# Two feed-forward tiles ahead of the last decoded weight piece, and one wait on another engine

**Profiler page.** How to read it: one execution, slowest core, us unless ns; L and a number is a source line. 1 busy time by engine, 2 the same in 40 slices (tenths; PEclk the granted TensorE clock), 3 DMA queues, 4 the chain that set the end, 5 groups by cost and what they waited for, 6 DMA issues and landing times. The chain is left out here.

```text
span 1239.6 us, 21038 instructions
## 1 busy us (share of the span) xinstructions
PE 1174.7 (95%) x6434; PEld 982.1 (79%) x6434; DVE 976.3 (79%) x2082; ACT 960.1 (77%) x2036; POOL 929.4 (75%) x941
## 2 busy tenths in 40 slices
PE   6999899869999999999999999999999999878898
PEld 4778688657888888888888888888888888756788
DVE  6777312267999999999999999998998999688755
ACT  3788522248999999999999999999999999856422
POOL 1544422369999999999999999999999999735311
PEclk9999999978999999999999999999999999988879
DMA  6444200103011010110101101011010100001001
GB/s 215 160 172 160 103 1 1 30 1 99 9 44 35 18 52 5 48 35 18 51 2 52 34 19 44 9 52 35 18 40 13 52 22 18 18 1 61 1 18 51
DMA packets 56205, 56.36 MB, mean 45 GB/s; under 512 B 2976, under 2 KB 44320, under 8 KB 56096
## 3 DMA queue, kind: packets, MB, share of 16 engines
q1 hardware_dynamic: 55280, 54.42, 13.6%
q10 hardware_dynamic: 816, 0.60, 0.2%
HBM read 36.14 MB, written 18.87 MB: 44 GB/s over the span
## 5 line engine op out<-in xcount | busy, mean ns | idle before, releaser
L1108 POOL TENSOR_TENSOR a_g<-a_g,a_e 128x128 f32<-128x128 f32 (+7 forms) x256 | 361.6, 1428 | 5.3 <-ACT a_e L975 2.7
L1171 DVE CUSTOM_DVE_ANT_0 a_e<-a_scores,a_g 128x128 f32<-128x128 f32 (+7 forms) x256 | 189.8, 755 | 27.0 <-issue 13.3
L1200 DVE SCALAR_TENSOR_TENSOR a_rot_b<-a_bank,a_bias,a_sin 64x512 f32<-64x512 f32 x256 | 192.1, 750 | 3.7
L975 ACT ACTIVATE a_e<-a_e,a_nmax 128x128 f32<-128x128 f32 (+7 forms) x256 | 192.1, 778 | 0.0
L984 ACT ACTIVATE a_e<-a_g 128x128 f32<-128x128 f32 (+7 forms) x256 | 176.2, 688 | 13.1 <-POOL a_g L1108 12.8
L1337 PE MATMUL a_bank<-ident,a_g 128*128 128x128 f32 x1152 | 170.0, 275 | 10.1 <-DVE a_z_lo L1240 2.7
L966 ACT ACTIVATE a_g<-a_scores 128x128 f32<-128x128 f32 (+7 forms) x256 | 162.6, 650 | 17.3 <-PE a_scores L80 13.7
L1123 POOL TENSOR_TENSOR a_rot_a<-a_rot_a,a_rot_b 128x512 f32<-128x512 f32 x128 | 164.9, 1288 | 12.0 <-DVE a_rot_b L1200 11.9
L1337 PEld LDWEIGHTS a_bank<-ident,a_g 128*128 128x128 f32 x1152 | 136.3, 141 | 24.3 <-POOL a_g L1108 6.6
L1254 DVE SCALAR_TENSOR_TENSOR acc<-a_bank,a_rec,acc 128x256 f32<-128x256 f32 x256 | 106.5, 477 | 28.7 <-PE a_bank L1380 28.7
L78 PE MATMUL a_bank<-xt_hi,a_w_hi 128*128 128x512 f32 x256 | 108.3, 423 | 8.6 <-DVE a_rot_b L1200 5.0
(11 more groups left out here) (246 smaller groups left out, 3371.5 us busy)
## 6 DMA issues: line engine op xcount, KB each, us to landing
v_scr<-f_v_out SPq DMA_DIRECT2D x64, 256.0 KB, 2.4
a_v<-v_scr SPq DMA_DIRECT2D x32, 512.0 KB, 4.5
a_raw<-in_w_qkv SPq DMA_DIRECT2D x16, 385.5 KB, 3.2
acc<-in_x SPq DMA_DIRECT2D x4, 512.0 KB, 8.5
a_raw_o<-in_w_o SPq DMA_DIRECT2D x16, 128.0 KB, 2.0
out<-acc SPq DMA_DIRECT2D x8, 256.0 KB, 2.2
f_raw_v<-in_w_qkv SPq DMA_DIRECT2D x3, 518.0 KB, 4.6
f_idx<-in_idx SPq DMA_DIRECT2D x2, 688.0 KB, 10.9
```

What stands on the lines that cost most here:

```text
L975: act.activation(r, r, ACT.Exp, bias=nmax[:, w.batch, t:t + 1], scale=1.0).then_inc(exp_done, 1)
L1108: pool.tensor_tensor(a, a, e[:, t % 4, 0:(t + 1) * P], ALU.mult).then_inc(mult_done, 1)
L1171: dve.tensor_tensor_reduce(e[:, j % 4, 0:(j + 1) * P], scores[j % 2][:, score_columns(j)], g[:, j % 4, 0:(j + 1) * P], SCALE, 0.0, ALU.mul ...
L1200: last = dve.scalar_tensor_tensor(out=rot_b[b:b + 64, m % 2, :], in0=ps[a:a + 64, :], scalar=bias[a:a + 64, mat:mat + 1], in1=sin[a:a + 64 ...
```

**Timings so far.**

| | before |
|---|---|
| median of 3 runs | 1240.28 us |
| the profiled execution's own time | 1241.3 us |
| its span in the profile | 1239.6 us |
| TensorE busy (PE) | 1174.7 us, 95% |
| VectorE busy (DVE) | 976.3 us, 79% |
| ScalarE busy (ACT) | 960.1 us, 77% |
| GpSimd busy (POOL) | 929.4 us, 75% |
| granted TensorE clock, mean | 0.969 |

**Task.**

```python
xn = _layernorm(x)
w  = lut[idx]                        # three matrices: gate, up (688 x 256), down (256 x 688)
h  = silu(xn @ w_gate.T) * (xn @ w_up.T)
x  = x + attention(xn) + h @ w_down.T    # 16 heads; their values come from xn @ W_V + b_V
```

**Patch.** In the order of work of ScalarE, GpSimd and VectorE the tiles 0 and 1 of the first group (EARLY = 2) are put ahead of the last piece's halves; on VectorE tile 0 stands behind the third and tile 1 behind the fifth of the last piece's seven predicated copies. The wait for all value stores leaves ScalarE's first tile and stands on GpSimd, ahead of its first `f_ht_lo`. TensorE's program is the same.

```diff
--- before.py
+++ after.py
@@ -295,6 +295,8 @@
 
         ACT_CANDS = 6
 
+        EARLY = 2
+
         def bias_row(q):
 
             return down[0:1, 3, :] if q == 0 else xtb[q - 1][0:1, :]
@@ -397,10 +399,6 @@
 
                 m = ISIZE[i]
                 act.wait_ge(gate_done, c * IT + i + 1)
-
-                if c == 0 and i == 0:
-                    for k in range(4):
-                        act.wait_ge(v_stored[k], 16 * NV // 4)
                 if c or i >= 2:
                     act.wait_ge(h_done, c * IT + i - 1)
                 act.activation(sg[0:m, i % 2, :], gate[i % 2][0:m, :], ACT.Silu).then_inc(silu_done, 1)
@@ -408,6 +406,11 @@
                 if c:
                     act.wait_ge(down_step, c * IT)
                 act.activation(ht_hi[0:m, i, :], h32[0:m, i % 2, :], ACT.Copy).then_inc(hhi_done, 1)
+
+            def upper_weights(m):
+                off, cols = PIECES[m]
+                act.wait_ge(sel_done, 7 * (m + 1))
+                act.activation(w_hi[:, off:off + cols], candidate(m, 0, cols), ACT.Copy).then_inc(whi_done, 1)
 
             roots(0)
             value_weights(0)
@@ -438,19 +441,14 @@
                         values(done)
                         done += 1
                 if m:
-                    off, cols = PIECES[m - 1]
-                    act.wait_ge(sel_done, 7 * m)
-                    act.activation(w_hi[:, off:off + cols], candidate(m - 1, 0, cols),
-                                   ACT.Copy).then_inc(whi_done, 1)
-            off, cols = PIECES[-1]
-            act.wait_ge(sel_done, 7 * len(PIECES))
-            act.activation(w_hi[:, off:off + cols], candidate(len(PIECES) - 1, 0, cols),
-                           ACT.Copy).then_inc(whi_done, 1)
+                    upper_weights(m - 1)
             for n in range(done, NV):
                 values(n)
-            for c in range(G):
-                for i in range(IT):
-                    hidden(c, i)
+            for i in range(EARLY):
+                hidden(0, i)
+            upper_weights(len(PIECES) - 1)
+            for n in range(EARLY, G * IT):
+                hidden(n // IT, n % IT)
 
         @block.gpsimd
         def _(pool):
@@ -470,10 +468,20 @@
                                    wv_hi[:, q % 2, :, :].bitcast(F32).rearrange("p k (i n) -> p k i n", i=4),
                                    ALU.subtract).then_inc(wvlo_done, 1)
 
+            def lower_weights(m):
+                off, cols = PIECES[m]
+                pool.wait_ge(whi_done, m + 1)
+                pool.tensor_tensor(w_lo[:, off:off + cols], candidate(m, 0, cols),
+                                   w_hi[:, off:off + cols].bitcast(F32), ALU.subtract).then_inc(wlo_done, 1)
+
             def hidden(c, i):
 
                 m = ISIZE[i]
                 pool.wait_ge(hhi_done, c * IT + i + 1)
+
+                if c == 0 and i == 0:
+                    for k in range(4):
+                        pool.wait_ge(v_stored[k], 16 * NV // 4)
                 pool.tensor_tensor(ht_lo[0:m, i, :], h32[0:m, i % 2, :],
                                    ht_hi[0:m, i, :].bitcast(F32), ALU.subtract).then_inc(hlo_done, 1)
 
@@ -498,17 +506,12 @@
                 if m in (1, 4, 7):
                     value_weights(m // 3 + 1)
                 if m:
-                    off, cols = PIECES[m - 1]
-                    pool.wait_ge(whi_done, m)
-                    pool.tensor_tensor(w_lo[:, off:off + cols], candidate(m - 1, 0, cols),
-                                       w_hi[:, off:off + cols].bitcast(F32), ALU.subtract).then_inc(wlo_done, 1)
-            off, cols = PIECES[-1]
-            pool.wait_ge(whi_done, len(PIECES))
-            pool.tensor_tensor(w_lo[:, off:off + cols], candidate(len(PIECES) - 1, 0, cols),
-                               w_hi[:, off:off + cols].bitcast(F32), ALU.subtract).then_inc(wlo_done, 1)
-            for c in range(G):
-                for i in range(IT):
-                    hidden(c, i)
+                    lower_weights(m - 1)
+            for i in range(EARLY):
+                hidden(0, i)
+            lower_weights(len(PIECES) - 1)
+            for n in range(EARLY, G * IT):
+                hidden(n // IT, n % IT)
 
         @block.vector
         def _(dve):
@@ -617,10 +620,12 @@
                         dve.copy_predicated(candidate(m, j, cols), bit[:, m % 2, b, 0:cols],
                                             candidate(m, j + step, cols)).then_inc(sel_done, 1)
                         n += 1
-            for c in range(G):
-                for i in range(IT):
-                    hidden(c, i)
-                add_down(c)
+                        if m == len(PIECES) - 1 and n - 7 * m in (3, 5):
+                            hidden(0, (n - 7 * m - 3) // 2)
+            for n in range(EARLY, G * IT):
+                hidden(n // IT, n % IT)
+                if n % IT == IT - 1:
+                    add_down(n // IT)
 
         @block.tensor
         def _(pe):
```

**Estimate beforehand.** TensorE was taken as the limit but for one hole; closing it (3.3 us) and keeping the clock up (1.4 us) gave 1240.3 - 4.7 = 1235.6 us, range 1233.0 to 1239.5 us.

**After the run.** Faster: a run takes 0.53% less time than it did.

The changed kernel takes 1234.36 us (median of 6 runs, 1233.20 to 1236.15) against 1239.98 us before (median of 6, 1238.99 to 1244.58). The ratio is 0.9947 with a 95% interval of 0.9935 to 0.9960, so the gain is 5.0 to 8.1 us. The profiled execution took 1233.76 us and has a span of 1232.0 us.

The account below looks back on a forecast made before the run.

Parts of the forecast that it names:

- The hole costs 3.3 us: TensorE behind tile 1's up product: idle 136.78 to 140.10 us, 3.32 us, until VectorE makes tile 0's h; the change closes it.
- The first product h is done at 136.1 us: VectorE, tile 0: with the change h is done at about 136.1 us, before TensorE finishes tile 1 at 136.78.
- The low clock behind the hole: TensorE behind the hole: granted clock 0.71 over 5 us, a loss of about 1.4 us that the change should win back.
- The wait for the value stores costs nothing: GpSimd: the store wait ends before its first lower half at about 136.8 us, so it costs nothing.
- What is added: VectorE stands about 1.4 us for the Silu mid-selection; the last piece's lower half is ready near 141 instead of 138.5 us.
- the 11 us of room: Down products need the last piece's lower half only after some 11 us more of gate and up products.
- the way to a slower kernel: Tile 2's Silu, behind piece 11's upper half, comes late: two 3 us TensorE stalls, low clocks, near 1243 us; slower by over 0.5%: 0.03.
- Everything behind simply shifts: Behind the hole TensorE is busy without a break, so the gain reaches the front block's end and later blocks shift.

**Why the prediction was right.**

The main cause of the gain is that TensorE no longer stands idle between the feed-forward tiles 1 and 2 of the first group. The distance from the last matmul of tile 1 to the first of tile 2 fell from 3.72 us to 0.23 us, the spacing of its neighbours, so 3.5 us were won there. Behind the old hole the clock was low, which cost 1.3 to 1.5 us more, and a later delay of 0.1 us is new: together 4.7 to 4.9 us. Just that is missing after the change between the last value product and the last down product, called the stretch here: it took 106.34 and 106.60 us in two traces before, 101.67 and 101.68 us in two after. The prediction's sum was 3.3 + 1.4 = 4.7 us. The measured medians fell by 5.6 us and, when taken once more, by 4.6 us. The steps, one by one:

- **The hole costs 3.3 us, and the work on the last weight piece, ahead of the first Silu in program order, makes it.** Right. In the old order ScalarE waited for VectorE's whole selection of the last weight piece, then wrote its upper half, loaded the Silu table and took the first Silu, and all that time TensorE waited for the first product h. With one tile instead of two ahead of the last piece the hole came back one tile later, 1.74 us long, and the stretch grew by 1.75 us.
- **The first product h is done at 136.1 us, before TensorE is through with tile 1.** Right to 0.1 us: it was ready at 133.32 us in a trace that ran 2.78 us ahead, so at 136.10 us on the scale of the trace before.
- **The low clock behind the hole goes too, 1.4 us.** Right. When the hole in the kernel before was filled with 14 products that nothing uses, tile 2 started no earlier, yet the clock stayed at 1.00 in place of 0.71 and the stretch took 105.06 us, 1.3 to 1.5 us less (one trace; over ten runs the ratio was 0.9976, 0.9964 to 0.9989).
- **The wait for the value stores costs nothing once it stands on GpSimd.** Right: GpSimd's first lower half of h started at 134.06 us, 136.84 us on the scale of the trace before (136.8 were predicted), and what it had waited for was ScalarE's upper half, not a store. But the prediction gave the wait's move no weight, and it has one. With the order changed and the wait left on ScalarE, ScalarE stood 1.88 us for the last value store, the hole was 1.24 us, and the kernel took 1237.92 us (ratio 0.9969, 0.9949 to 0.9988); the stretch was 103.53 us. With the wait moved and the order left, the stretch was 106.59 us, nothing won. So the order alone brings 2.8 to 3.1 us, and the wait's move 1.9 us more, but only on top of it: the last store, issued at 130.86 us, ended the wait 3.5 us later. In the old order the store's landing was hidden behind the selection.
- **What is added, the wait of VectorE in its selection and the later end of the last piece, lies off the path.** Right in the main. VectorE stood 1.66 + 0.20 us for the two Silus, where 1.4 us were predicted. The last piece's lower half was ready at 139.34 us, or 142.1 us on the scale of the trace before, later than the 141 us that were predicted; one predicated copy took 1.67 us in place of 0.6 us while GpSimd worked beside it. The down products began 5.9 us behind that, at 145.19 us, and the first of them that read this piece started at 150.93 us, so the 11 us of room that were predicted hold for these alone. The Silu of tile 2, queued behind the upper half of the last piece, did come late; that was the way to a slower kernel that the prediction named, two stalls of 3 us and 1243 us. TensorE's gate product of tile 4 started 0.35 us behind its neighbour in place of 0.23 us: the cost was 0.1 us.
- **Everything behind simply shifts.** Right as far as it can be seen: what follows the last down product took 1002.4 and 1002.2 us before, 1002.3 and 1003.3 us after.

Two things are open. First, the prediction gave 0.80 to a change within 0.5% and 0.17 to a faster kernel beyond it. The first ratio, 0.9947 (0.9935 to 0.9960), lies just beyond, the second, 0.9955 (0.9940 to 0.9971), just within; on which side a measurement falls is luck. Second, a gain ahead of the stretch isn't ruled out. The last value product started anywhere between 128.06 and 130.99 us in eight traces, and the changed kernel's first trace had the earliest start. But 1.4 to 1.6 us of it are a low clock near 40 us, which all three traces with two tiles ahead are without and all five others have. The prediction had nothing of it, and whether the change or chance took it away is not shown.

**What to carry to other kernels.**

When two phases meet, look for the first small result of the new phase that waits in an engine's program order behind the last work of the old one, although only the order ties them; and put it ahead. Here two tiles went ahead, as many as there are banks to refill; with one the hole moved by a tile and was still 1.74 us. More than two weren't tried. A wait that costs nothing may be the next in line once the longer one in front of it is gone: before a reordering, look when each wait of the moved instruction would end, and reckon with the slowest transfer of its kind, not with the median (here 4.6 us and 2.4 us). A gain of a few microseconds is best read between two fixed places of the traces, where it repeated within 0.3 us, while whole runs scattered by several.

**What the runs showed of the hardware.**

- **The clock fell behind the same idle time in some traces and not in others.** Behind the hole of 3.3 us the granted clock fell in all three traces that had it, and behind the holes of 1.24 and 1.74 us (one trace each) it stayed at 1.00. But behind an idle time of 2.34 or 2.35 us among the value products near 40 us, which all eight traces have, it was low in five (the kernel before twice, with the wait moved alone, with the hole filled, with one tile ahead) and stayed at 1.00 in three (the changed kernel twice, with the order changed alone). The windows from 40 to 45 us of the kernel before and of the changed one:

```profile
40.00:45.00 5.00, 5.00 (x16) 3.91 (x16) 3.22 (x3) 5.00 (x10) 5.00 (x4) 0.66 0.41 157
```

```profile
40.00:45.00 5.00, 5.00 (x23) 4.04 (x22) 3.82 (x2) 5.00 (x10) 4.73 (x2) 1.00 0.43 165
```

The same program text runs there in both. By the window the dip costs about 5 x (1 - 0.66) = 1.7 us; from the first matmul behind the idle time to the last value product the traces with it take 1.4 to 1.6 us longer. Each of the two kernels traced twice came out the same both times, so chance is a guess here and not shown.

At the start of the program it does differ for one kernel. These are two of the first value products of the changed kernel, in its first trace and in its second:

```profile
14.81 0.39 PE L656 MATMUL f_down<-f_wv_lo,xt_hi 128*128 128x512 f32 x1
15.04 0.39 PE L657 MATMUL f_down<-f_wv_hi,xt_lo 128*128 128x512 f32 x1
```

```profile
15.26 0.63 PE L656 MATMUL f_down<-f_wv_lo,xt_hi 128*128 128x512 f32 x1
15.69 0.63 PE L657 MATMUL f_down<-f_wv_hi,xt_lo 128*128 128x512 f32 x1
```

In the first trace none of the value products took over 0.47 us there, in the second the first nine took 0.60 to 0.77 us. The windows from 15 to 20 us have a granted clock of 1.00 in both, so only the matmuls tell of it. The Trainium skill ("TensorE: Matmul & The Clock Gate", What's actually happening) says that the number of slow matmuls at the start of one kernel differs from run to run; these two traces agree.

- **The Silu table load took 1.28 us and no more.** In the changed kernel the upper half ended at 130.69 us, the load began at 130.70 us and the Silu started at 132.00 us, 1.31 us in all. The Trainium skill ("ScalarE: Activation LUTs", What ACT_TABLE_LOAD costs) gives about 1283 ns for the load, which agrees, and about 1380 ns more for a drain with it, which no trace here shows at this place.

- **A predicated copy on VectorE slows beside GpSimd.** In the changed kernel, in the timeline of VectorE and GpSimd:

```profile
133.71 0.59 DVE L620 COPY_PREDICATED f_chosen<-f_bit,f_cand 128x384 f32<-128x384 int32 x1
...
135.94 1.29 POOL L485 TENSOR_TENSOR f_ht_lo<-f_h,f_ht_hi 115x512 fp32r<-115x512 f32 x1 [0.52 <-ACT f_ht_hi L408]
136.01 1.67 DVE L620 COPY_PREDICATED f_chosen<-f_bit,f_cand 128x384 f32<-128x384 int32 x1
```

The same predicated copy takes 0.59 us by itself and 1.67 us when it starts 0.07 us behind the start of a GpSimd subtraction of 1.29 us; the kernels with the order alone and with one tile ahead show 1.66 and 1.67 us at the like place. In all three the copy ends 0.44 or 0.45 us behind the end of the subtraction, as if it made hardly any way before. VectorE's product h isn't slowed: it takes 0.69 us beside such a subtraction too (134.50 us, beside one from 134.06 to 135.42 us). That GpSimd holds the copy up is read from these overlaps alone; it wasn't tried by itself.
